# GpSimd subtracts the second query block's row maximum in SBUF, with its other work spread over the heads and the banks turned in the order 2, 0, 1

### What does this kernel compute?

```python
mod = (_silu(c) @ wmod).reshape(8, 6, 1, -1)         # sa, ca, ga, sb, cb, gb; |ga|, |gb| at least 0.25
h = _layernorm(x) * (1 + ca) + sa
q, k, v = split(h @ Wqkv + bqkv)                     # B, 16 heads, 512, 8
att = einsum('bhqd,bhkd->bhqk', q, k) * hd**-0.5 + fire_bias   # bias [1, H, T, T], -inf above the diagonal
y = einsum('bhqk,bhkd->bhqd', softmax(att), v)
x = x + ga * (y @ Wproj + bproj)
h = _layernorm(x) * (1 + cb) + sb
scores = sigmoid(h @ w_router.T) * one_hot(top_1)
expert_out = ((up * silu(gate)) @ down_proj), gate, up = (scores * h) @ gate_up_proj   # per expert
x = x + gb * (silu(h @ w_gate.T) * (h @ w_up.T) @ w_down.T + expert_out.sum(0))
```

### Which lines change?

Of the six matmuls per head that subtract a row maximum, the two for query block 1 are dropped. VectorE writes that block's maximum to a new f32 tile, and GpSimd subtracts it in SBUF (128x256) before the transposes. The banks are turned, and the exponentials taken, in the order 2, 0, 1 instead of 0, 1, 2. GpSimd's other work is issued in small portions behind the subtraction of each head. The turn of h2, the router, the ranks and the choice of experts move to other heads: 13 to 14, 14 to 15, 1 to 3 and 0 to 2.

```diff
--- before.py
+++ after.py
@@ -60,6 +60,7 @@
 STORED = 16 * len(TERMS_Q)
 
 BANKS = [[(0, 0, 0)], [(1, 1, 0), (3, 3, 3 * P)], [(2, 2, 0)]]
+TURN_ORDER = (2, 0, 1)
 BANK_COLS = [4 * P, 4 * P, 2 * P]
 PCOL = {0: 0, 1: 4 * P, 3: 7 * P, 2: 8 * P}
 
@@ -68,7 +69,7 @@
 PREP = ("xT", "q", "k")
 ONCE = ("mods",)
 ENDING = ("wup", "wdn")
-ORDER = ("ranks", "mods", "V", "wup", "xT", "nat1", "q", "turn_y", "wdn", "k", "proj", "nat0", "h2T", "logits")
+ORDER = ("mods", "V", "ranks", "wup", "xT", "nat1", "q", "turn_y", "wdn", "k", "proj", "nat0", "h2T", "logits")
 
 
 def jobs(post, prep, route):
@@ -141,6 +142,7 @@
         biased = sb("biased", [P, 2, CAUSAL])
         rowmax = sb("rowmax", [P, 2, NQ], bf16)
         last_max = sb("last_max", [P, 2, 1])
+        second_max = sb("second_max", [P, 2, 1])
         neg_max = sb("neg_max", [P, 2, 1])
 
 
@@ -345,6 +347,8 @@
         scores_free = sem("scores_free")
         max_ready = sem("max_ready")
         shifted = sem("shifted")
+        second_ready = sem("second_ready")
+        second_shifted = sem("second_shifted")
         turned_ready = sem("turned_ready")
         turned_free = sem("turned_free")
         av_done = sem("av_done")
@@ -697,13 +701,13 @@
                 pool.tensor_tensor(xr[:, :, :], xr[:, :, :], modbc[:, 1:2, :].to_broadcast([P, NQ, C]), ALU.add)\
                     .then_inc(xr_ready, 1)
 
-            def scatter(b):
+            def scatter(b, rows_of=range(NQ)):
 
                 pool.wait_ge(gb_rows_loaded, b * 16 + 16)
                 pool.wait_ge(masked_ready, b + 1)
                 pool.wait_ge(dest_ready, b + 1)
                 pool.sem_inc(pool_waits_passed, 1)
-                for i in range(NQ):
+                for i in rows_of:
                     pool.indirect_dma_start(sorted_d, bass.IndirectOffsetOnAxis(ap=dest[:, i:i + 1], axis=0),
                                             rows[:, i, :], None).then_inc(scattered, 16)
 
@@ -722,20 +726,36 @@
                                        w_dn_plain.rearrange("p (a c) -> p a c", a=2),
                                        gb_all[:, b:b + 1, :].to_broadcast([P, 2, C]), ALU.mult).then_inc(w_dn_folded, 1)
 
-            def norm2(b):
-
-                pool.wait_ge(rstd2_ready, b + 1)
-                pool.sem_inc(pool_waits_passed, 1)
-                for i in range(NQ):
+            def norm2_rows(b, rows_of):
+
+                if rows_of[0] == 0:
+                    pool.wait_ge(rstd2_ready, b + 1)
+                    pool.sem_inc(pool_waits_passed, 1)
+                for i in rows_of:
                     last = pool.tensor_scalar(xr[:, i, :], x1[:, i, :], mv2[:, i, 0:1], rstd2[:, i:i + 1],
                                               ALU.subtract, ALU.mult)
-                last.then_inc(norm2_step, 1)
+                if rows_of[-1] == NQ - 1:
+                    last.then_inc(norm2_step, 1)
+
+            def norm2_scale(b):
+
                 pool.wait_ge(norm2_step, b * 2 + 1)
                 pool.tensor_tensor(xr[:, :, :], xr[:, :, :], modbc[:, 2:3, :].to_broadcast([P, NQ, C]), ALU.mult)\
                     .then_inc(norm2_step, 1)
+
+            def norm2_shift(b):
+
                 pool.wait_ge(norm2_step, b * 2 + 2)
                 pool.tensor_tensor(xr[:, :, :], xr[:, :, :], modbc[:, 3:4, :].to_broadcast([P, NQ, C]), ALU.add)\
                     .then_inc(h2_ready, 1)
+
+            def lower_second(b, h):
+
+                u, s = b * 16 + h, h % 2
+                pool.wait_ge(second_ready, u + 1)
+                second = biased[:, s, OFF[1]:OFF[2]]
+                pool.tensor_tensor(second, second, second_max[:, s, :].to_broadcast([P, 2 * P]), ALU.subtract)\
+                    .then_inc(second_shifted, 1)
 
             def power(b, var, out, ready, done):
                 pool.wait_ge(ready, b + 1)
@@ -760,26 +780,33 @@
             def batch(b, post, prep, route):
 
                 job = {j: first_job(b) + n for n, j in enumerate(jobs(post, prep, route))}
-                if prep:
-                    power(b + 1, var_eps, rstd, var_ready, rstd_ready)
-                if post:
-                    scale_proj(b - 1)
-                if prep:
-                    for n in range(4):
-                        split_step(b + 1, job["q"], n)
-                if post:
-                    shift_residual(b - 1)
-                if prep:
-                    for n in range(4, 8):
-                        split_step(b + 1, job["k"] - 1, n)
-                elif route:
-                    scatter(b - 2)
-                if post:
-                    power(b - 1, var_eps2, rstd2, var2_ready, rstd2_ready)
-                    norm2(b - 1)
-                if prep and route:
-                    scatter(b - 2)
-
+                for h in range(H):
+                    if h < H - 1:
+                        lower_second(b, h + 1)
+                    elif prep:
+                        lower_second(b + 1, 0)
+                    if h == 1 and post:
+                        scale_proj(b - 1)
+                    if h == 1 and prep:
+                        power(b + 1, var_eps, rstd, var_ready, rstd_ready)
+                    if h == 7 and post:
+                        shift_residual(b - 1)
+                    if prep:
+                        for n in {6: (0, 1), 7: (2,), 8: (3, 4), 9: (5, 6), 10: (7,)}.get(h, ()):
+                            split_step(b + 1, job["q"] if n < 4 else job["k"] - 1, n)
+                    if h == 11 and post:
+                        power(b - 1, var_eps2, rstd2, var2_ready, rstd2_ready)
+                        norm2_rows(b - 1, (0, 1))
+                    if h == 12 and post:
+                        norm2_rows(b - 1, (2, 3))
+                        norm2_scale(b - 1)
+                    if h == 13 and post:
+                        norm2_shift(b - 1)
+                    if route and h in (10, 13, 14, 15):
+                        i = (10, 13, 14, 15).index(h)
+                        scatter(b - 2, (i,))
+
+            lower_second(0, 0)
             batch(0, False, True, False)
             pad_fronts(range(HALF))
             batch(1, True, True, False)
@@ -830,10 +857,10 @@
                 u = b * 16 + h
                 if h % 4 == 0:
                     act.wait_ge(av_done, b * 4 + h // 4 + 1)
-                for k in range(3):
-                    act.wait_ge(turned_ready, u * 3 + 6 + k + 1)
-                    c0, n = (h % 8) * CAUSAL + 4 * P * k, BANK_COLS[k]
-                    act.activation(probs[:, c0:c0 + n], turned_bank[k][:, 0:n], ACT.Exp).then_inc(turned_free, 1)
+                for n, k in enumerate(TURN_ORDER):
+                    act.wait_ge(turned_ready, u * 3 + 6 + n + 1)
+                    c0, cols = (h % 8) * CAUSAL + 4 * P * k, BANK_COLS[k]
+                    act.activation(probs[:, c0:c0 + cols], turned_bank[k][:, 0:cols], ACT.Exp).then_inc(turned_free, 1)
 
             def shift(b, h):
 
@@ -898,7 +925,7 @@
                         shift(b, h + 1)
                     elif prep:
                         shift(b + 1, 0)
-                    if h == 1 and route:
+                    if h == 3 and route:
                         exp_score(b - 2)
                         take_ranks(job["ranks"])
                     if h == 2 and post:
@@ -918,9 +945,9 @@
                         take_w_dn(job["wdn"])
                     if h == 10:
                         y_copy(b, 0)
-                    if h == 13 and post:
+                    if h == 14 and post:
                         copy_h2T(b - 1, job["h2T"])
-                    if h == 14 and post:
+                    if h == 15 and post:
                         take_logits(job["logits"])
 
 
@@ -1126,9 +1153,8 @@
                     last = V.tensor_tensor_reduce(
                         out=biased[:, s, OFF[i]:OFF[i] + n], in0=score_bank[k][:, c0:c0 + n],
                         in1=bias_v[:, head_of(h), OFF[i]:OFF[i] + n], scale=1.0, scalar=MASKED, op0=ALU.add, op1=ALU.max,
-                        accum_out=rowmax[:, s, i:i + 1] if i < NQ - 1 else last_max[:, s, :])
-                    if i != 1:
-                        last.then_inc(scores_free, 1)
+                        accum_out=second_max[:, s, :] if i == 1 else rowmax[:, s, i:i + 1] if i < NQ - 1 else last_max[:, s, :])
+                    last.then_inc(second_ready if i == 1 else scores_free, 1)
                     if i == 2:
                         dve.wait_ge(scores_free, u * 3 + 4)
                         V.tensor_scalar(neg_max[:, s, :], last_max[:, s, :], -1.0, None, ALU.mult)\
@@ -1231,10 +1257,10 @@
                 job = {j: first_job(b) + n for n, j in enumerate(jobs(post, prep, route))}
                 for h in range(H):
                     maxima(b, h)
-                    if h == 0 and route:
-                        choose(b - 2, first_job(b))
                     if h == 1 and prep:
                         norm1_stats(b + 1)
```

(16 more changed lines are left out.)

### What did one profiled run look like?

The page is one execution under the profiler, slowest core; times in us unless marked ns, Lnnn a source line. Parts: engine busy times, 40 slices in busy tenths (PEclk is TensorE's granted clock), DMA queues, the critical chain, the costliest instruction groups (busy, mean ns, idle before and its releaser), DMA issues.

```text
span 672.9 us, 17147 instructions
## 1 busy us (share of the span) xinstructions
PE 583.0 (87%) x5165; PEld 381.6 (57%) x5166; DVE 435.6 (65%) x1829; ACT 395.2 (59%) x781; POOL 276.5 (41%) x350
## 2 busy tenths in 40 slices
PE   1876239999999999999999999997999799999970
PEld 0322126666666677676667666674765556666650
DVE  5989237676768668668668668665775464544533
ACT  4987016777776777677677677775765122444430
POOL 5466400730760740650650560560343420555550
PEclk9998859999999999999999999999999799999995
DMA  2498931452543533533534534537315863243308
GB/s 41 102 196 210 224 121 50 156 168 71 172 152 118 167 128 108 165 124 110 168 121 112 172 114 116 161 112 220 120 42 154 273 208 86 74 110 97 106 17 249
DMA packets 75484, 91.16 MB, mean 135 GB/s; under 512 B 10495, under 2 KB 59393, under 8 KB 75436
## 3 DMA queue, kind: packets, MB, share of 16 engines
q1 hardware_dynamic: 71628, 82.14, 42.4%
q0 software_dynamic: 3808, 8.43, 3.6%
HBM read 53.26 MB, written 27.77 MB: 120 GB/s over the span
## 4 chain that ended last, share of the span: by engine, by line
PE 68%; DVE 10%; DMA 8%; issue 5%; POOL 3%; SPq 3%; ACT 1%; DVEq 0%; POOLq 0%
PE turned_bank L1488 22%; PE y_bank L1505 10%; PE score_bank L1472 8%; PE turned_bank L1491 6%; PE score_bank L1743 5%; DVE probs L1265 3%; PE misc L1452 2%; DMA bias<-biased 2%; PE turned_bank L1679 2%; PE misc L1440 2%; DMA later<-in_L_attn_x_dram 2%; DMA kf<-feature_terms 1%; DVE biased L1276 1%; PE turned_bank L1750 1%; POOL routed_out L806 1%
## 5 line engine op out<-in xcount | busy, mean ns | idle before, releaser
L1126 DVE CUSTOM_DVE_ANT_0 biased<-score_bank,bias 128x512 f32<-128x512 f32 (+3 forms) x512 | 227.7, 485 | 98.7 <-PE score_bank L1472 59.0
L836 ACT ACTIVATE probs<-turned_bank 128x512 f32<-128x512 f32 (+1 forms) x384 | 182.6, 526 | 101.8 <-PE turned_bank L1488 101.5
L1488 PE MATMUL turned_bank<-ident,biased 128*128 128x128 f32 x1280 | 220.5, 285 | 0.2 <-ACT biased L843 0.2
L1488 PEld LDWEIGHTS turned_bank<-ident,biased 128*128 128x128 f32 x1280 | 157.4, 142 | 32.7 <-issue 20.0
L1491 PE MATMUL turned_bank<-neg_ident,rowmax 128*128 128x128 bf16 x768 | 151.5, 221 | 0.0
L843 ACT ACTIVATE biased<-biased,neg_max 128x512 f32<-128x512 f32 x128 | 92.5, 723 | 24.2 <-DVE neg_max L1134 24.2
L1472 PE MATMUL score_bank<-kf,qf 48*128 48x512 bf16 (+3 forms) x512 | 72.1, 306 | 29.8 <-DMA kf<-feature_terms 20.1
L1491 PEld LDWEIGHTS turned_bank<-neg_ident,rowmax 128*128 128x128 bf16 x768 | 85.3, 111 | 0.0
L1505 PE MATMUL y_bank<-probs,vaug 128*32 128x512 f32 (+3 forms) x1024 | 82.0, 438 | 0.0
L1472 PEld LDWEIGHTS score_bank<-kf,qf 48*128 48x128 bf16 x512 | 27.9, 94 | 85.0 <-issue 41.8
L806 POOL DMA_INDIRECT routed_out<-biased,bias x47 | 46.0, 978 | 58.6 <-issue 30.2
(11 more groups left out here) (222 smaller groups left out, 822.1 us busy)
## 6 DMA issues: line engine op xcount, KB each, us to landing
qf<-feature_terms SPq DMA_DIRECT2D x64, 192.0 KB
kf<-feature_terms SPq DMA_DIRECT2D x64, 192.0 KB
bias<-biased SPq DMA_DIRECT2D x11, 640.0 KB, 5.6
feature_terms<-parts SPq DMA_DIRECT2D x16, 384.0 KB, 3.1
bias<-sorted_rows SPq DMA_DIRECT2D x47, 128.5 KB, 2.1
feature_terms<-parts SPq DMA_DIRECT2D x16, 256.0 KB, 4.9
bias<-_L_ffn_gate_up_proj_dram SPq DMA_DIRECT2D x16, 256.0 KB, 5.0
bias<-later SPq DMA_DIRECT2D x5, 640.0 KB, 6.1
```

What stands on the lines that cost most here:

```text
L836: act.activation(probs[:, c0:c0 + n], turned_bank[k][:, 0:n], ACT.Exp).then_inc(turned_free, 1)
L1126: last = V.tensor_tensor_reduce(out=biased[:, s, OFF[i]:OFF[i] + n], in0=score_bank[k][:, c0:c0 + n], in1=bias_v[:, head_of(h), OFF[i]:OFF ...
L1488: last = mm(dst, biased[:, s, OFF[i] + j * P:OFF[i] + j * P + P], ident[:, :], is_transpose=True, start=True, stop=(i == NQ - 1))
```

### How long did it take before?

| | |
|---|---|
| median of 3 runs | 675.69 us (675.35 to 678.33) |
| profiled execution, its own time and its span | 674.67 us, 672.9 us |
| busy: PE, PE weight loads, DVE, ACT, POOL | 583.0 (87%), 381.6 (57%), 435.6 (65%), 395.2 (59%), 276.5 us (41%) |
| PE, DVE, ACT, POOL busy in 240 to 305 us | 64.58, 47.05, 46.55, 26.22 us of 65.00; TensorE clock granted in full |
| PE, transposes of scores (L1488) and subtractions of a maximum (L1491) | x1280, mean 285 ns; x768, mean 221 ns |
| PE waits between 110 and 480 us in all | 7.1 us, 5.0 of them one wait for issue |
| ACT, exponentials (L836) and shifts (L843) | x384, mean 526 ns; x128, mean 723 ns |
| DVE, bias and maxima (L1126) | x512, mean 485 ns |
| POOL, power (L742), 128x4 | x16, mean 1031 ns |

### What was predicted before the run?

The prediction took TensorE to bound the attention loop. From 675.7 us it took 10 us of gain over eight batches and added back 3 us for GpSimd and VectorE: 668.7 us, predicted as 668.5 us, range 659 to 681 us.

### What happened to the run time?

The kernel now needs 10.9% more time.

The changed kernel takes 750.69 us (median of 4 runs, 746.84 to 756.35) against 677.01 us of the kernel before beside it: a ratio of 1.109, 95% interval 1.101 to 1.118. That is 74 us slower, far outside the forecast range of 659 to 681 us.

A forecast was written before the change was run, and what follows sets the result against it.

The forecast's parts named there:

- the price of GpSimd: Late second block around heads 11 and 12, and VectorE's choice of experts sharing head 2: 0.4 us a batch, 3 us in all.
- TensorE is the bound: Attention loop: TensorE busy about 64.6 of each 65 us; two subtractions fewer in each of 128 heads give at most 14 us.
- Short heads: Heads with little other TensorE work, going through ScalarE: bank 2 first lengthens them from 2.46 to 2.65 us, some four a batch.
- The sum: Per batch: four heads lose 0.15 us each, others win 0.11, moved jobs win 0.5: -1.2 us, near -10 over eight.
- The moved jobs: Turn of h2 and the ranks, moved into the short heads, fill their slack and win another 0.5 us or so.
- GpSimd's backlog around heads 11 and 12: New subtraction (0.75 us per head) plus power and norm2 rows (0.79 us each) exceed a period; second block may come late.
- The sentence on the slower side: Each head waits for GpSimd or the late shift, TensorE's queue behind: 0.1 us net per head, 688 us; slower 0.19.

### Why was the prediction wrong?

**The main cause of the 74 us is the order of work in GpSimd's queue.** GpSimd executes in order, and the change put instructions that the heads need behind others that wait for a DMA or are long. Runs that undid two such places gave back 45 of the 74 us; the rest is read from traces.

**The step that failed** is the price of GpSimd. The prediction took back 0.4 us a batch for late work of GpSimd and VectorE together, 3 us in all. It reckoned with how long GpSimd's instructions run, and put at nothing what they wait for and what would then stand behind them.

- *First place, 27.4 us.* In head 1 the scaling of the projection weights Wproj, which waits for the DMA of the modulation row, was put ahead of the power that makes rstd (one over the standard deviation, for the next batch's layer norm). In batch 4, the worst case, GpSimd stood 4.88 us for that DMA, VectorE 5.51 us for rstd, TensorE 5.33 us for the maxima behind it. TensorE's granted clock then was 0.50 to 0.53 (1.2 GHz) from 347 to 356 us, and 1.00 (2.4 GHz) from 356 on. With the scaling moved to head 4 the kernel took 723.3 us instead of 750.7; with only the two instructions swapped back 721.2 us; and the old kernel with nothing but this swap took 691.6 us instead of 676.0.
- *Second place, 17.4 us.* Two blocks of eight DMAs that write padding rows hold the queue for some 10 us each (150.3 to 160.4 us in one of them), and the first subtractions and the power of the next batch stand behind them. With the scaling in head 4 and these DMAs dealt out one to a head, the kernel fell from 723.3 to 705.9 us. It is called the mended kernel below.
- *The rest, about 30 us.* The profiles of the mended kernel and the kernel before differ by 30.2 us: 11.3 us behind the last shift (ScalarE's subtraction of a row maximum, once a head), 16.1 us in batches 2 to 6 (3.1 to 3.5 each), 4.0 us in batch 7, and a gain of 1.2 us up to batch 1. These are read from the traces; no run undid them.

Point by point, with the time of a head taken between the starts of two shifts:

- *TensorE is the bound, so a removed matmul is worth 0.055 us, at most 14 us in all.* Right as to the price. Full heads fell by 0.12 us (4.53 to 4.41, 3.04 to 2.92), for two matmuls. The step that treated this bound as safe failed: it held only as long as no other queue had a long wait in a head's path.
- *Short heads lengthen from 2.46 to 2.65 us by the bank order.* Right: 2.69 us, and 2.40 us with the banks turned in the order 0, 1, 2. The sum then counted 0.15 us for such a head, though its two times are 0.19 apart; four heads a batch make that 1.3 us over the kernel. In batch 0, which has few of the moved jobs, gain and loss nearly cancel: 51.33 us against 51.56. In batch 1 of the mended kernel the first 13 heads take 41.16 us against 41.14. So a core of the change that costs no wait is worth about nothing, where the sum had 0.7 us a batch.
- *The moved jobs win 0.5 us a batch.* Right for one of them and wrong for the whole. In batch 1 of the mended kernel, which has the turn of h2 but no routing, the last three heads fell from 9.96 to 9.07 us. In a batch with routing the moved ranks and choice of experts cost more. Head 4 to 5 went from 2.89 to 4.09 us in the mended kernel, since TensorE waits 1.4 us per batch for ScalarE's copy of the ranks before the transposes of x. Head 2 to 3 went from 3.43 to 4.23 us; there VectorE does the maxima, the choice of experts and the normalisation one behind the other. With the choice and the ranks back in heads 0 and 1 (and the scaling in head 4) a batch took 54.6 instead of 54.5 us, as VectorE then waited for the later logits, and head 2 to 3 stayed at 4.33 us, with VectorE waiting 1.51 us for rstd.
- *GpSimd's backlog around heads 11 and 12 costs part of 0.4 us a batch.* The place was right and the size too small. Heads 11 to 16 lose 1.0 us net in the mended kernel, though the turn of h2 moved away wins 0.6 us in one of them; TensorE waits up to 0.70 us at a time for the subtraction.
- *The modulation DMA and the padding DMAs were in no term of the sum.* This is where the price of GpSimd failed most. The profile before had both, in the two lines below. The wait of 41.5 us was harmless there, as nothing that a head needs stood behind it. The sentence on the slower side did name waits for GpSimd, but priced them as 0.1 us a head, spread evenly, and so reached 688 us.

```profile
L692 POOL TENSOR_TENSOR Wproj_b<-Wproj,later 128x128 f32<-128x128 f32 x8 | 3.9, 486 | 41.5 <-DMA later<-modulation 41.5
...
L714 POOL DMA_INDIRECT sorted_rows<-empty_row,pad_row x16 | 15.7, 983 | 4.7 <-issue 4.4 <-POOL parts L686 0.3
```

- *The price of a stall.* The heads between 2 and 6 of batch 4 take 23.2 us in the changed kernel and 14.8 us with the scaling in head 4. The 8.5 us between them hold TensorE's wait of 5.3 us and the half clock behind it. TensorE's subtractions with two transposes between them were 0.54 us apart there (347.96 and 348.50 us) instead of 0.28. The Trainium skill, "TensorE: Matmul & The Clock Gate", section "What's actually happening", says that the throttled state is the default and that activity releases it; this trace agrees, with 0.50 behind the wait and 1.00 again later.

```profile
347.96 0.31 PE L1519 MATMUL turned_bank<-neg_ident,rowmax 128*128 128x128 bf16 x1
...
348.50 0.31 PE L1519 MATMUL turned_bank<-neg_ident,rowmax 128*128 128x128 bf16 x1
```

- *The end.* The scattering of one batch's rows now goes in portions up to head 15, so its last part ran at 580.4 us, 2.5 us behind the last shift. The next scatter waited 8.57 us for its rows and began 17.0 us behind that shift, where it began 9.9 us behind it before. TensorE waits 8.9 us instead of 2.3 in the shared expert, and the granted clock is 0.58 in 600 to 610 us, where 0.66 was the lowest of such 10 us stretches there before. That the portions are what delays this is argued from the order of the waits, and not tried.

The Trainium skill, "Perfetto Trace Analysis", section "Tensor Engine Instruction (MATMUL, LD_WEIGHTS)", calls ScalarE, VectorE and GpSimd strict FIFO. The traces here agree: in the changed kernel the power, whose input had been ready since 335.6 us, ran at 343.31, right behind the scaling that had waited for the DMA. And the Trainium skill, "GPSIMD Engine Reference", section "4.1 Engine selection", puts two-input elementwise work on GpSimd at about twice VectorE's time; here a 128x512 multiplication took 1277 ns on GpSimd and one of the same size 722 ns on VectorE, in the means of the kernel before. That price was not what cost the time: with 613 ns a head on GpSimd, batch 1 of the mended kernel took 50.2 us against 51.1 before.

### What carries over to other kernels?

Before an engine that is off the path is given a link that every iteration needs, go through its whole queue and list for each instruction what it waits for and how long, and not only how long it runs: each of those waits now lies on the path. Put work that waits for a DMA as late as its first user allows, and deal out blocks of long instructions. A wait that is harmless in the profile before, as the 41.5 us for the modulation row were here, is a price as soon as something urgent stands behind it.

### What did the runs show of the hardware?

- Around one stall of TensorE of 5.33 us, which ended at 346.17 us, the granted clock was 1.00 in 341 to 344 us, 0.76 in 344 to 347, 0.50 to 0.53 from 347 to 356, and 1.00 from 356 to 359 us.
- An indirect DMA of padding rows holds GpSimd for 0.96 us, with 0.30 us between two of them; eight in a row took 10.1 us.
- A 256 KB load that repeats one modulation row over 128 partitions took 7.4 us from issue to landing in the changed kernel and 5.9 us before, at nearly the same place between the loads of features; in three of the other runs it took 5.5 to 6.8 us. What in the traffic made the difference was not tried.
- The subtraction of 128x256 f32 with a broadcast column took 613 ns on GpSimd, less than the 776 ns of a 128x256 multiplication in the kernel before, whose second operand is a row of 128 used for both halves.
